# A two-layer graph network on one Trainium2 core: band-split transfers, kept turned weights, stride-0 column spreads and a share of the one-hots on ScalarE

## What was changed

Transfers of `x` and of the output are issued as two bands of partitions, 112 and 13, in place of one of 125. In the counting stage, of the chunks from number 15 on, every fourth `oh_src` (39 of 170) is made by ScalarE with an Abs and a Relu, six chunks ahead; the one-hot buffers grow from 8 to 16. Columns are spread by matmuls whose left operand is the column read with stride 0 and whose right operand is the identity, so VectorE builds no diagonals. At the end of counting the largest values of the first rows are spread, and turned into softmax rows, before the later ones. In the spline layer VectorE copies 26 turned weights of the first half from PSUM into the room of weights already used; the second half reads these copies and turns 10 weights only, eight of them from a weight loaded a second time. The order of steps in the second half changes to match.

```diff
-NB = 8
+NB = 16
+SHARED_FROM, SHARED_EVERY, SHARED_AHEAD = 15, 4, 6
+BANDS = ((0, 112), (112, P))
...
+FIRST_KEPT = 2 + NS
+KEPT = STEPS - FIRST_KEPT
+TURNED = tuple(range(STEPS)) + tuple(range(STEPS + KEPT, 2 * STEPS))
...
+def shared(k):
+    return k >= SHARED_FROM and k % SHARED_EVERY == SHARED_EVERY - 1
+
+def shared_count(k):
+    return (k - SHARED_FROM) // SHARED_EVERY + 1
...
-        def diagonal(dve, diag, col, p, tiles):
-            eye = ident[0:p, 0:p].rearrange("p (o c) -> p o c", o=1).broadcast_to([p, tiles, p])
-            val = col.rearrange("p (t o) -> p t o", o=1).broadcast_to([p, tiles, p])
-            return dve.tensor_tensor(diag, eye, val, ALU.mult)
+        def spread(pe, out, column, rows):
+            return pe.matmul(out, column.broadcast_to([rows, P]), ident[0:rows, 0:rows], start=True, stop=True)
...
+        def kept_weight(q):
+            if q >= STEPS:
+                q = STEP_ORDER.index(STEP_ORDER[q])
+            it, c = STEP_ORDER[q]
+            if c == SILU:
+                return bases[it - 2][:, :, :].rearrange("p t i -> p (t i)")
+            return raws[it - 1].rearrange("p t (c i) -> p (t c) i", i=F)[:, c, :]
...
         def turned_weight(q):
-            return ps[:, 5 + q % 2, :]
+            return ps[:, 5 + q % 2, :] if is_turned(q) else kept_weight(q)
...
-            sp.dma_start(x_f[:, :, :], x.rearrange("(j p) f -> p j f", p=P)).then_inc(x_in, 16)
+            xv = x.rearrange("(j p) f -> p j f", p=P)
+            for lo, hi in BANDS:
+                sp.dma_start(x_f[lo:hi, :, :], xv[lo:hi, :, :]).then_inc(x_in, 16)
...
+            sp.wait_ge(w_turned, STEPS)
+            sp.dma_start(raws[3][:, :, :], sw[:, :, 0:1024]).then_inc(reload_in, 16)
+            sp.wait_ge(w_lo, STEPS + 2)
+            for it in range(2):
+                sp.dma_start(bases[it][:, :, :], bw[:, :, it * 128:(it + 1) * 128]).then_inc(reload_in, 16)
...
-                sp.dma_start(ov[:, lo:hi, :], x_f[:, lo:hi, :]).then_inc(stored, 16)
+                for p, e in BANDS:
+                    sp.dma_start(ov[p:e, lo:hi, :], x_f[p:e, lo:hi, :]).then_inc(stored, 16)
...
+            def onehot_src_act(k):
+                n = shared_count(k)
+                at_least(act, fast.chunks_summed, k - NB + 1)
+                at_least(act, onehot_act, n - 1)
+                act.activation(off[:, :], iota[:, 0:128], ACT.Abs, bias=ec[:, 0, k:k + 1], scale=-1.0)\
+                   .then_inc(off_ready, 1)
+                act.wait_ge(off_ready, n)
+                act.activation(oh_src[:, k % NB, :], off[:, :], ACT.Relu, bias=ones[0:P, 0:1], scale=-1.0)\
+                   .then_inc(onehot_act, 1)
...
             for k in range(TIMELINE + 1):
+                if shared(k + SHARED_AHEAD) and k + SHARED_AHEAD < KC:
+                    onehot_src_act(k + SHARED_AHEAD)
...
                 at_least(dve, fast.chunks_summed, k - NB + 1)
-                onehot_src(k, k % NB)
+                if not shared(k):
+                    onehot_src(k, k % NB)
...
-                if k == T_ROW_AT[0] - 2:
-                    dve.wait_ge(st_ready, 2 * J)
-                    diagonal(dve, dgn[:, :, :], st[:, 1, :], P, J).then_inc(dgn_ready, 1)
-                if k == S_ROW_AT[0] - 2:
-                    dve.wait_ge(side_ready, side("t_row", len(ROUNDS) - 1) + 1)
-                    diagonal(dve, dgn[:, :, :], st[:, 0, :], P, J).then_inc(dgn_ready, 1)
...
+            largest_z(0)
+            largest_z(1)
+            softmax_rows(0)
+            largest_z(2)
...
+            def keep_weight(q):
+                if FIRST_KEPT <= q < STEPS:
+                    dve.tensor_copy(kept_weight(q), turned_weight(q)).then_inc(w_kept, 1)
...
             pipeline(2 * DUOS, (0, first_half_added), (0, lambda d: weight_low(2 * d + 1)), (2, cube),
-                     (1, skip_first(basis_low)), (2, fold),
+                     (0, lambda d: keep_weight(2 * d + 1)), (1, skip_first(basis_low)), (2, fold),
                      (0, lambda d: weight_low(2 * d + 2) if d < 2 * DUOS - 1 else None), (2, part_pair),
+                     (0, lambda d: keep_weight(2 * d + 2)),
...
             def count(k):
                 pe.wait_ge(fast.onehot_ready, k + 1)
+                if shared(k):
+                    pe.wait_ge(onehot_act, shared_count(k))
...
+            def spread_largest(r):
+                pe.wait_ge(mx_step, 2 * r + 2)
+                pe.wait_ge(*((zm_row, 1) if r == 2 else (side_taken, side("z_row", 0))))
+                for n, j in enumerate(range(*ROUNDS[r])):
+                    last = spread(pe, ps[0:P, side_bank("z_row", r), n * P:(n + 1) * P], mx[:, j:j + 1], P)
+                last.then_inc(side_ready, 1)
+
+            turn_round(pe, LAST_BANKS[0], 0).then_inc(last_turned, 1)
+            spread_largest(0)
+            turn_round(pe, LAST_BANKS[1], 1).then_inc(last_turned, 1)
+            turn_round(pe, LAST_BANKS[2], 2).then_inc(last_turned, 1)
+            spread_largest(1)
+            spread_largest(2)
...
             def turn_weight(q):
                 at_least(pe, w_lo, q - 1)
-                pe.wait_ge(raw_in[STEP_ORDER[q % STEPS][0]], 32)
+                if q < STEPS:
+                    at_least(pe, w_kept, q - 1 - FIRST_KEPT)
+                    pe.wait_ge(raw_in[STEP_ORDER[q][0]], 32)
+                else:
+                    pe.wait_ge(w_kept, KEPT)
+                    pe.wait_ge(reload_in, 48)
...
-                    if n == 2 and q + 2 < Q:
+                    if n == 2 and q + 2 in TURNED:
                         turn_weight(q + 2)
```

More of the change, by code:

```diff
@@ L58 @@
 PAIRS = NS // 2
-DUO_ORDER = [(it, k) for first in (0, 2)
-             for it, k in [(first, SILU)] + [(first + i, k) for i in range(2) for k in range(PAIRS)]]
-DUOS = len(DUO_ORDER)
+IT_ORDER = (0, 1, 2, 3, 1, 2, 3, 0)
+DUO_ORDER = ([(0, SILU)] + [(it, k) for it in (0, 1) for k in range(PAIRS)] +
+             [(2, SILU)] + [(it, k) for it in (2, 3) for k in range(PAIRS)] +
+             [(2, SILU)] + [(it, k) for it in (1, 2, 3) for k in range(PAIRS)] +
+             [(0, SILU)] + [(0, k) for k in range(PAIRS)])
+DUOS = len(DUO_ORDER) // 2
 STEP_ORDER = [s for it, k in DUO_ORDER
               for s in ([(it, SILU), (it + 1, SILU)] if k == SILU else [(it, k), (it, k + PAIRS)])]
+FIRST_KEPT = 2 + NS
+KEPT = STEPS - FIRST_KEPT
+TURNED = tuple(range(STEPS)) + tuple(range(STEPS + KEPT, 2 * STEPS))
 CODES = J * BW * CB
@@ L205, in gnn_kernel @@
             [("crc", [P, J, NP], U16)])
-        (oh_src, oh_key, oh_all, stage, iota, stage_h,
+        (oh_src, oh_key, oh_all, stage, iota, stage_h, off,
          raw0, base0, raw1, base1, w1h, w1l, w2h, w2l) = region(
@@ L210, in gnn_kernel @@
              ("stage", [P, J, BW * CB], F32), ("iota", [P, CODES], F16),
-             ("stage_h", [P, J, 128], F16)],
+             ("stage_h", [P, J, 128], F16), ("off", [P, 128], F16)],
             [("raw0", [128, FT, 1024], F32), ("base0", [128, FT, 128], F32),
@@ L245, in gnn_kernel @@
             [("x1_parts", [P, 2, 2, HALF, F], R32)])
-        (dgn, key, key_all, hi_of, start_of, off_start, viol, dga, wab, agg, zt) = region(
+        (key, key_all, hi_of, start_of, off_start, viol, wab, agg, zt) = region(
             "place_6", 20096,
-            [("dgn", [P, J, P], F32), ("key", [P, KC], F32), ("key_all", [P, KC], F32), ("hi_of", [P, KC], F32),
-             ("start_of", [P, KC], F32), ("off_start", [P, KC], F32), ("viol", [P, 4], F32),
-             ("dga", [128, 2, FT, 128], F32), ("wab", [P, 2, F], F32)],
+            [("key", [P, KC], F32), ("key_all", [P, KC], F32), ("hi_of", [P, KC], F32),
+             ("start_of", [P, KC], F32), ("off_start", [P, KC], F32), ("viol", [P, 4], F32), ("wab", [P, 2, F], F32)],
             [("agg", [128, FT, NP], F32)],
@@ L294, in gnn_kernel @@
         wa_ready = sem("wa_ready")
-        dga_ready = sem("dga_ready")
         st_ready = sem("st_ready")
-        dgn_ready = sem("dgn_ready")
         viol_step = sem("viol_step")
@@ L301, in gnn_kernel @@
         padded = sem("padded")
+        off_ready = sem("off_ready")
+        onehot_act = sem("onehot_act")
         x_hi_ready = sem("x_hi_ready")
@@ L311, in gnn_kernel @@
         s_row_ready = sem("s_row_ready")
-        zm_step = sem("zm_step")
         zm_row = sem("zm_row")
@@ L341, in gnn_kernel @@
         w_turned = sem("w_turned")
+        w_kept = sem("w_kept")
+        reload_in = sem("reload_in")
         w_hi = sem("w_hi")
@@ L448, in gnn_kernel @@
         M_BANKS = (0, 1, 2, 3)
-        SPLIT_AT = STEPS + STEP_ORDER.index((FT - 1, 0))
+        SPLIT_AT = STEPS + KEPT
         OUT_GROUPS = ((0, 3), (3, 6), (6, 8), (8, J))
@@ L492, in is_silu, with is_turned, turned_count @@
         def is_silu(d):
-            return DUO_ORDER[d % DUOS][1] == SILU
+            return DUO_ORDER[d][1] == SILU
         def pair_of(d):
-            return d // DUOS * FT * PAIRS + sum(k != SILU for _, k in DUO_ORDER[:d % DUOS])
```

(87 more changed lines are left out.)

## The computation

```python
# layer 0: graph attention, then a spline layer
HW = h @ W;  s = HW @ a[:512, 0];  t = HW @ a[512:, 0]
e = leaky_relu(s[row] + t[col], 0.2)
m = segment_max(e, row);  ex = exp(e - m[row])
att = ex / segment_sum(ex, row)[row]
agg = segment_sum(att[:, None] * h[col], row)
basis = b_splines(agg, grid)                     # 8 functions of each input feature
out0 = silu(agg) @ base_w.T + einsum('nip,oip->no', basis, spline_w)
x1 = layernorm(x + out0)
# layer 1: sum over neighbours, two dense layers, batch norm
g = segment_sum(x1[src], dst) + x1
z = relu(g @ W1 + b1) @ W2 + b2
out = layernorm(x1 + batchnorm(z) * gamma + beta + x1)
```

## Where the time went without the edit

| what | value |
|---|---|
| time, median of 3 runs (lowest to highest) | 651.88 us (651.67 to 652.98) |
| the profiled execution: its own time, span | 652.48 us, 650.7 us |
| busy: TensorE, VectorE, ScalarE, GpSimd | 566.4 (87%), 460.1 (71%), 397.8 (61%), 20.0 us (3%) |
| load of `x` (125 partitions) | 2500 KB |
| load of one spline weight (128 partitions) | 2048 KB, 10.5 us from issue to landing |
| stores of the output (125 partitions) | 750, 750, 500 and 500 KB |

### Profiler output for the unedited kernel

How to read it: one execution, slowest core, us unless ns; L and a number is a source line. 1 busy time by engine, 2 the same in 40 slices (tenths; PEclk the granted TensorE clock), 3 DMA queues, 4 the chain that set the end, 5 groups by cost and what they waited for, 6 DMA issues and landing times.

```text
span 650.7 us, 7872 instructions
## 1 busy us (share of the span) xinstructions
PE 566.4 (87%) x2833; PEld 463.6 (71%) x2833; DVE 460.1 (71%) x1005; ACT 397.8 (61%) x574; POOL 20.0 (3%) x39
## 2 busy tenths in 40 slices
PE   5677787499999499999999999999999999999630
PEld 2333453289999378888888788888888889999630
DVE  6899998877876478869986799868787640202390
ACT  0345755657666988688777787787863446253450
POOL 1000000000000000000000000000000102020100
PEclk9766966689999989999999999999999999999975
DMA  4200000520000700000000000000002200000013
GB/s 149 86 1 0 2 2 1 214 79 1 1 1 1 289 2 1 0 1 2 1 1 1 0 2 1 0 2 2 0 1 64 65 2 1 1 1 0 1 43 114
DMA packets 10667, 18.41 MB, mean 28 GB/s; under 512 B 2324, under 2 KB 4542, under 8 KB 10627
## 3 DMA queue, kind: packets, MB, share of 16 engines
q1 hardware_dynamic: 10627, 17.89, 7.9%
HBM read 15.33 MB, written 2.56 MB: 27 GB/s over the span
## 4 chain that ended last, share of the span: by engine, by line
PE 65%; DVE 15%; issue 8%; DMA 4%; ACT 3%; POOL 1%; SPq 0%; POOLq 0%; ACTq 0%; DVEq 0%
PE ps L1567 13%; PE ps L1569 13%; PE ps L1568 13%; PE ps L1542 5%; DMA x_f<-in_x 4%; PE ps L1532 3%; PE ps L1534 3%; DVE oh_key L1004 3%; PE ps L1533 3%; DVE oh_src L998 2%; PE ps L1602 2%; PE ps L1603 2%; DVE covered L437 2%; DVE weighed L993 2%; PE ps L1424 2%
## 5 line engine op out<-in xcount | busy, mean ns | idle before, releaser
L1567 PE MATMUL ps<-wh,bh 128*125 128x512 f32 x360 | 149.1, 414 | 10.3 <-DVE wl L1215 7.5
L1569 PE MATMUL ps<-wh,bl 128*125 128x512 f32 x360 | 142.8, 397 | 0.0
L1568 PE MATMUL ps<-wl,bh 128*125 128x512 f32 x360 | 142.4, 396 | 0.0
L1215 DVE TENSOR_TENSOR wl<-ps,wh 128x512 fp32r<-128x512 f32 x72 | 49.5, 688 | 51.2 <-ACT wh L779 51.0
L779 ACT ACTIVATE wh<-ps 128x512 fp32r<-128x512 f32 x72 | 43.0, 598 | 69.1 <-PE ps L1569 67.5
L1567 PEld LDWEIGHTS ps<-wh,bh 128*125 128x125 f32 x360 | 67.5, 187 | 24.5 <-DVE wl L1215 7.9
L1424 PE MATMUL ps<-oh_key,oh_src 125*128 125x230 f16 (+24 forms) x315 | 65.3, 314 | 22.4 <-DVE oh_key L1004 21.4
L1569 PEld LDWEIGHTS ps<-wh,bl 128*125 128x125 f32 x360 | 67.2, 187 | 17.1
L1568 PEld LDWEIGHTS ps<-wl,bh 128*125 128x125 f32 x360 | 67.4, 187 | 13.5
L1424 PEld LDWEIGHTS ps<-oh_key,oh_src 125*128 125x128 f16 x315 | 27.4, 112 | 56.7 <-DVE oh_key L1004 47.0
L1220 DVE TENSOR_TENSOR bl<-duo,bh 128x1250 fp32r<-128x1250 f32 x36 | 52.4, 1455 | 1.8 <-ACT bh L787 1.8
(11 more groups left out here) (173 smaller groups left out, 1038.2 us busy)
## 6 DMA issues: line engine op xcount, KB each, us to landing
raw<-in_L_gnn_spline_w SPq DMA_DIRECT2D x4, 2048.0 KB, 10.5
x_f<-in_x SPq DMA_DIRECT2D x1, 2500.0 KB
out<-x_f SPq DMA_DIRECT2D x2, 750.0 KB
w_st<-in_L_gnn_W SPq DMA_DIRECT2D x1, 1024.0 KB, 6.0
base<-in_L_gnn_base_w SPq DMA_DIRECT2D x4, 256.0 KB, 11.5
w1f<-in_L_gnn_W SPq DMA_DIRECT2D x1, 1024.0 KB, 5.2
w2f<-in_L_gnn_W SPq DMA_DIRECT2D x1, 1024.0 KB, 5.2
out<-x_f SPq DMA_DIRECT2D x2, 500.0 KB
```

Of the source, the lines that this page charges most:

```text
L1567: pe.matmul(o, high, wh[q % 2][:, :], start=start, stop=False)
L1568: pe.matmul(o, high, wl[q % 2][:, :], start=False, stop=False)
L1569: last = pe.matmul(o, low, wh[q % 2][:, :], start=False, stop=stop)
```

## Expected

The prediction saw four places with separate limits: few-engine transfers, VectorE in counting, the chain between counting and attention, TensorE in the spline layer. 10.5 + 10 + 2.5 + 9 = 32 off 651.9 gave 620 us, 80% range 611 to 630.

## Measured

The edit saved 4.2% of the run time.

| | before | after |
|---|---|---|
| time, median | 652.18 us (651.67 to 652.98, 4 runs) | 625.1 us (624.65 to 625.35, 4 runs) |
| ratio after / before | | 0.9583, 95% interval 0.9566 to 0.96 |
| span of the profiled execution | 650.7 us | 622.9 us |
| busy: TensorE, VectorE, ScalarE | 566.4, 460.1, 397.8 us | 548.1, 462.6, 424.4 us |

A forecast was written before the change was run, and what follows sets the result against it.

The forecast's parts named there:

- this term: End of the kernel, the output stores: 10.5 us saved by transfers in bands that use all engines.
- the step that 112 partitions use all engines: Transfers of x and output: if 112 partitions use all engines, as 128 do, the last 500 KB need some 5 us.
- the last 500 KB alone: End of the kernel: the last store runs alone for 16 us at a DMA share of 0.30, about 5 engines.
- The early load of `x`: Counting: the wait for x, together with the earlier pair of diagonals, was put at some 2.5 us.
- Counting was forecast at 10 us: Counting, 28 to 113 us: bound by VectorE, busy 83.3 of 85 us; up to 14 us possible, 10 us counted.
- 39 one-hots moved to ScalarE: Counting: 39 one-hots of 241 ns each leave VectorE, 9.4 us.
- 4 us of 14 given back: Counting: TensorE and ScalarE come near the new length and block copies delay one-hots, so 10 of up to 14 us count.
- these smaller parts: Counting: two diagonals 2.9 us; the earlier pair of diagonals and the wait for x some 2.5 us more.
- The step from counting to attention: Between counting and attention: the diagonals and the late rows leave the chain, 2.5 us.
- The spline layer: Spline layer: TensorE is the bound; 11.4 us of turns saved, 2.5 us taken off for copies, net 9 us.
- 26 turns of 0.44 us: Spline layer, second half: 26 turns of 0.44 us leave TensorE, 11.4 us.
- the price of the copies: Spline layer, first half: about 18 us of VectorE copies fall unevenly into 27 us of idle time; 2.5 us taken off.

## Looking back

### Why the forecast held in total, and which of its terms were off

**The main cause is the number of partitions of the transfers of `x` and of the output.** With the two bands cut at 115 and 10 partitions instead of 112 and 13 the kernel took 641.25 us instead of 625.1; put alone into the kernel before, the bands of 112 and 13 took it from 652.17 to 638.63 us. Of these 13.5 us, 11.6 are the stores that run on after the last computing instruction: 16 us at a DMA share of 0.30 on 125 partitions, 16.6 us at 0.32 on 115 and 10, and 4.4 to 4.6 us at 0.67 to 0.62 on 112 and 13.

The forecast gave this term 10.5 us, by the step that 112 partitions use all engines as the spline weights' 128 do; the measured gain is 11.4. The step held, but the reading behind its size did not. The forecast took the 16 us for the last 500 KB alone, and expected some 5 us for them on all engines. The 16 us were 1784 KB, what was left of four stores, at 114 GB/s, and the last 500 KB took only 4.4 us of them. Faster stores gain twice: they leave less behind while the engines still compute (954 KB), and move the rest at 205 GB/s. That 10.5 came so near 11.4 is luck.

The Trainium skill, "DMA: Bandwidth & Descriptors", section "Why a DMA increments its semaphore by 16 and not by 1", says that a transfer issued by the sequencer's hardware path is put on the largest number of engines, up to 16, that divides the slowest dimension of both sides. By that rule 125 and 115 partitions go on 5 engines, 112 on 16, 13 on 13 and 10 on 10. These runs agree: as the data of `x` land, its semaphore is updated 5 times with one transfer of 125 and 29 times, which is 16 + 13, with 112 and 13; the 17 updates with 115 and 10 fit 5 + 10 and one for each issue. A share of 0.30 is about 5 of 16.

The early load of `x` was under-weighed. It cost the kernel before only 1.5 us of waiting, and the bands alone ended counting 2.0 us earlier. With the rest of the change in place, VectorE reaches that point 2.3 us earlier: with the cut at 115 it waited 5.7 us for `x` and counting ended 4.9 us later, so that moving the cut lost 16 us in all.

**Counting was forecast at 10 us and gave 7.8, and the step behind it failed.** The forecast took 9.4 us off VectorE for 39 one-hots moved to ScalarE, with 4 us of 14 given back because both other engines come near the new length. With the one-hots put back on VectorE counting ended 0.85 us later and the kernel took 625.6 us: the move shows no gain, as this point differed by 1.7 us between two runs with the same counting. So 7.0 of the 7.8 us come without it: the early `x` (2.0 us, with the bands put alone into the kernel before) and the rest of the change there (5.0 us; the diagonals that VectorE no longer builds were 4.2 us of its time, and no run takes them alone). The forecast had these smaller parts at 5.4 us. That the whole came near 10 us is in part luck, since the largest part of it, the one-hots, gave next to nothing. The reason is the price on the other engine. The two ScalarE instructions of a one-hot took 0.40 us each, here in groups of the kernel after, 24 to 105 us (busy us, mean ns):

```profile
L696 ACT ACTIVATE oh_src<-off,ones 125x128 f16<-125x128 f16 x37 | 14.9, 402 | 1.2
L693 ACT ACTIVATE off<-iota,ec 125x128 f16<-125x128 f16 x37 | 14.8, 399 | 0.9
```

That is 0.80 us for what VectorE does in 0.24: 31 us of ScalarE for 9.4 of VectorE, where the forecast had estimated 0.3 us an instruction. From 24.5 to 104 us ScalarE went from 45.5 of 79.5 us, in this window of the kernel before, to 74.3, as full as VectorE:

```profile
24.50:104.00 79.50, 61.43 (x381) 32.21 (x379) 76.56 (x337) 45.47 (x59) 0.00 (x0) 0.76 0.02 5
```

ScalarE empties the counted blocks in the same order, and TensorE waited 13.4 us for its one-hots. Making them earlier (11 chunks ahead) removed that wait and put 9.2 us of waiting for ScalarE's row copies in its place, at the same time of 624.8 us. So the place of the one-hots in ScalarE's order is not it. Making a third fewer of them took the kernel to 623.4 us. That points to the amount of ScalarE's work, though no run changes this amount alone, as VectorE then makes the others. The Trainium skill, "VectorE: DVE Perf Modes", section "The TRN2 errata — SBUF-src ops pay a fixed extra latency per instruction", gives ScalarE 224 cycles at 1.2 GHz beside one for each element, an estimate of 0.29 us for these 128. The 0.40 us measured here, with a bias column read by each instruction, are more, and decide. The direction is the page's: small instructions are mostly fixed cost.

**The step from counting to attention was forecast at 2.5 us and gave 1.2.** In five other runs with the same code there it gave 0.3 to 0.8 us. The first softmax rows are indeed ready early, at 113.2 us, 8.0 us after the last chunk was counted instead of 11.2. But ScalarE's exponentials stand behind its last row copies in its order, and these wait for VectorE's last maxima, which the change put behind the softmax rows (timeline of the kernel after):

```profile
112.50 0.67 DVE L1159 TENSOR_TENSOR s_b<-s_b,zm_b 125x500 f32<-125x500 f32 x1
...
115.03 0.38 ACT L748 ACTIVATE zm_b<-ps 125x250 f32<-125x250 f32 x1 [1.35 <-PE ps L480]
115.30 0.64 ACT L775 ACTIVATE wk<-s_b,st 125x418 f32<-125x418 f32 x1
```

The exponential starts 2.1 us after its input is ready. This is read from the trace and was not tried by a run.

**The spline layer was forecast at 9 us net and gave 6.8** (292.0 to 285.2 us, first matmul to the first of the next layer). The saving was priced right: 26 turns of 0.44 us are 11.4 us, and the 41st to 62nd steps, with 20 turns fewer, took 77.9 us in place of 86.5. So was the price of the copies, which the forecast put at 2.5 us. With the copies cut from 512 to 8 columns the layer took 282.8 us in place of 285.2, which is 2.5 us before rounding. A copy took 0.68 us, and the idle 27 us of VectorE in the first half were not where the copies fell: for eight steps in which it also inverts and scales sums it was busy all the time, and TensorE lost 2.1 us there.

What the forecast put at nothing is another 2.1 us. About 1 us goes at the change of halves, with the copies or without them: steps 35 to 40, with six turns fewer, took 22.3 us with the copies cut, where 23.9 us less the turns are 21.2. The chain of waits of the kernel after shows VectorE there, where it adds five tiles ahead of the next weight split:

```profile
361.30 2.99 DVE x_f L1281 x5
364.29 0.60 DVE wl L1265
```

With the copies cut it stands there too:

```profile
360.91 2.99 DVE x_f L1281 x5
```

In the kernel before the only piece of VectorE in the chain there was one such sum of 0.70 us. A likely reason is that steps shorter by the turn leave TensorE less to do behind these sums; no run isolates it. Some 0.8 us more is the second step, and that is chance: it took 5.9 us before and 6.7 after, but in other runs with the same spline layer 5.6 us three times and 6.8 once. The three took 284.2 us for the layer, a gain of 7.8.

The four forecast terms were 10.5, 10, 2.5 and 9 us, in sum 32, and came out at 11.4, 7.8, 1.2 and 6.8, in sum 27.2, of a change of 27.1 us. The one that needed no other engine's spare time was the only one to come out larger than forecast. The clearest miss in mechanism is the work moved from VectorE to ScalarE.

### What to carry to other kernels

Look at the DMA share of a stretch in which nothing but transfers runs, and multiply its GB/s by its length to see which transfers they are: here 16 us at 114 GB/s were not the last 500 KB but 1784 KB of four stores. A share near 0.30 on 125 partitions was worth 11.4 us at the end of the kernel, for a split into 112 and 13. Before work is moved to a less busy engine, price it by that engine's own instruction of that size (here 0.80 us against 0.24) and add it to its busy time in that stretch, not over the span. Idle time of an engine counts only where the new work falls: 27 us of it in a half did not hold 18 us of copies without a wait.

### What was unexpected of the hardware

- A transfer on 115 partitions with a second one of 10 beside it was no faster than one on 125 (16.6 and 16 us of stores after the last computing instruction), though with 112 and 13 it was 4.6 us.
- A ScalarE instruction on 125 x 128 fp16 took 0.40 us, while VectorE's compare of the same size took 0.24 to 0.25.
